# Transposed input, 64x64 value tiles, row sums by ones, undivided projections and a token-row FFN in an eight-core attention layer

**Profiler page.** How to read it: one execution, slowest core, us unless ns; L and a number is a source line. 1 busy time by engine, 2 the same in 40 slices (tenths; PEclk the granted TensorE clock), 3 DMA queues, 4 the chain that set the end, 5 groups by cost and what they waited for, 6 DMA issues and landing times. The chain is left out here.

```text
span 4175.7 us, 55272 instructions; the slowest of 8 cores (4154.1 to 4175.7 us)
## 1 busy us (share of the span) xinstructions
PE 3137.8 (75%) x19520; PEld 1158.0 (28%) x19520; DVE 1055.3 (25%) x2489; ACT 2313.2 (55%) x2333; POOL 243.8 (6%) x260
## 2 busy tenths in 40 slices
PE   2554659996997899699969978996999789243565
PEld 1322213322333233233223332332332222121232
DVE  2221432211221222122112212221221000174453
ACT  1443017784775677477847756774778589110111
POOL 0111010001001000100010010001000100200000
PEclk9776769997998899799979988997999799565777
DMA  7443321102110211111021102111110000511101
GB/s 220 161 171 122 120 81 53 59 21 72 53 60 17 76 51 41 52 53 60 21 72 54 59 17 76 51 41 52 53 60 21 12 1 1 172 51 61 41 21 41
DMA packets 80354, 262.89 MB, mean 63 GB/s; under 512 B 6242, under 2 KB 40290, under 8 KB 61410
## 3 DMA queue, kind: packets, MB, share of 16 engines
q1 hardware_dynamic: 77282, 242.59, 17.0%
q0 software_dynamic: 2816, 16.78, 1.0%
HBM read 225.27 MB, written 34.08 MB: 62 GB/s over the span
## 5 line engine op out<-in xcount | busy, mean ns | idle before, releaser
L723 ACT ACTIVATE pt_sb<-ps_stB,mhat_sb 128x1024 bf16<-128x1024 f32 x1024 | 1189.4, 1161 | 380.4 <-PE ps_stB L602 380.4
L622 PE MATMUL ps_c<-pt_sb,v_aug 128*65 128x512 bf16 x4096 | 1300.6, 401 | 13.7 <-ACT pt_sb L723 12.9
L723 ACT ACTIVATE pt_sb<-ps_stA,mhat_sb 128x1024 bf16<-128x1024 f32 x1024 | 1190.9, 1163 | 161.7 <-PE ps_stA L602 161.6
L602 PE MATMUL ps_stA<-qT,kT 64*64 64x512 bf16 x4096 | 437.6, 414 | 42.2 <-ACT pt_sb L723 17.6
L602 PE MATMUL ps_stB<-qT,kT 64*64 64x512 bf16 x4096 | 433.1, 410 | 16.3 <-ACT pt_sb L723 1.4
L622 PEld LDWEIGHTS ps_c<-pt_sb,v_aug 128*65 128x65 bf16 x4096 | 292.3, 111 | 510.2 <-issue 507.3
L541 PE MATMUL ps_b<-xf_b,wkv_sb 128*128 128x512 bf16 x1024 | 277.0, 419 | 84.7 <-DMA xf_b<-xT_spill 84.7
L771 DVE TENSOR_SCALAR kpre<-ps_b,bk_sb 128x512 bf16<-128x512 f32 x128 | 96.1, 751 | 726.3 <-PE ps_b L541 726.3
L555 PE MATMUL ps_b<-xf_b,wkv_sb 128*128 128x512 bf16 x1024 | 256.6, 396 | 15.1 <-DVE rk L778 15.1
L602 PEld LDWEIGHTS ps_stA<-qT,kT 64*64 64x64 bf16 x4096 | 133.3, 105 | 456.2 <-issue 443.4
L602 PEld LDWEIGHTS ps_stB<-qT,kT 64*64 64x64 bf16 x4096 | 129.2, 104 | 459.6 <-issue 459.6
(11 more groups left out here) (113 smaller groups left out, 2138.5 us busy)
## 6 DMA issues: line engine op xcount, KB each, us to landing
xf_b<-xT_spill SPq DMA_DIRECT2D x128, 1024.0 KB, 4.8
xst_f<-x_full SPq DMA_DIRECT2D x16, 2048.0 KB, 8.1
xT_spill<-xfT_st POOLq DMA_DIRECT2D x16, 1024.0 KB, 4.6
ctx_spill<-ctx_hp SPq DMA_DIRECT2D x8, 1088.0 KB, 5.9
xo_c<-x_own SPq DMA_DIRECT2D x17, 512.0 KB, 4.1
ctxg<-ctx_spill SPq DMA_DIRECT2D x17, 512.0 KB, 5.0
xst_f<-x_own SPq DMA_DIRECT2D x4, 2048.0 KB, 11.1
out<-xo_c SPq DMA_DIRECT2D x16, 512.0 KB, 2.6
```

Source lines behind the costliest of these rows:

```text
L602: r = pe.matmul(st3[n % 2][half * 64:half * 64 + 64, h, 0:qn], kT2[hp % 2][h * 64:h * 64 + 64, c * 128 + half * 64:c * 128 + half * 64 + 6 ...
L622: r = pe.matmul(ps_c[h][0:65, 0:qn], v3[hp % 2][:, c, h * 65:h * 65 + 65], pt_sb[:, (n % 4) * 1024 + h * qn: (n % 4) * 1024 + (h + 1) * qn ...
L723: act.activation(pt_sb[:, (n % 4) * 1024:(n % 4) * 1024 + 2 * qn] .rearrange("p (b n) -> p b n", b=2), st3[n % 2][:, :, 0:qn], AF.Exp, bia ...
```

**Starting point.**

| what | value |
|---|---|
| median of 3 runs (lowest, highest) | 4179.1 us (4169.9, 4367.51) |
| span of the profiled execution | 4175.7 us |
| cores' spans in it | 4154.1 to 4175.7 us |
| busy: PE, ACT, DVE, POOL | 3137.8, 2313.2, 1055.3, 243.8 us |
| stage A, from the windows | 0 to 400 us |
| K and V of the first pair | to about 560 us |
| head pairs | about 560 to 3600 us |
| FFN stage | about 3610 to 4175 us |
| mean granted clock 1400 to 1800 us | 0.90 |
| first of the 40 slices | 220 GB/s |

**Reference program.**

```python
q, k, v = (h @ W + b for W, b in ...)          # D = 1024, 16 heads of 64
q = q * cos + rotate_half_interleaved(q) * sin  # k likewise
probs = softmax(q @ k.T / sqrt(64))             # S = 8192
ctx = probs @ v
x = layernorm(h + ctx)
x_prev = concat([0, x[:-1]])
xr = mu_r * x + (1 - mu_r) * x_prev             # xk with mu_k
r = sigmoid(xr @ W_r.T)
out = r * (square(relu(xk @ W_k.T)) @ W_v.T)
out = layernorm(x + out)
```

**Modification.** The host gives x transposed by 512-token tiles, the core's own tokens first, with RoPE tables in the same order and weights in the order of use. Q, K, V of the first pair are computed from it while x streams in. The rotation is a VectorE shuffle in place of a matmul. V is projected with tokens on partitions. Values are four 64x64 matmuls in two banks; row sums come from matmuls of the exponentials with ones. A scheduler places every other TensorE task as one piece between units. The gate and the second product of the FFN have tokens on partitions, so the output is not transposed.

```diff
+class Plan:
+    def tasks_of(self, p):      # (key, parts, earliest unit, deadline, after)
+        for i in range(WIN // 8):
+            out.append((("sum", n), 1, 8 * n + 9, 8 * n + 12, []))
+        for q in range(NQT):
+            out.append((("T2", t), 1, e, e + 20, [(("sum", 8 * t + 7), 3)]))
+            out.append((("T1", t), 1, e + 7, e + 22, [(("T2", t), 2)]))
...
+            for kt in range(KT):
+                b = w + 14 * kt
+                out.append((("K", n), 1, b, b + 4, [(("V", n - 1), 1)]))
...
+                out.append((("V", n), 1, b, b + 13, [(back, 1)]))
...
+def value_slots():
+            g = 64 * t + (4 if c < 2 else 5 if c < 4 else c + 2)
...
-                pe.matmul(ps_b6[:, :], rt2_sb[:, :], kpre_sb[n % 2][:, :], ...)
+                dve.stream_shuffle(rot, pre, SWAP)
...
-                    r = pe.matmul(ps_b6[:, :],
-                                  wkv_sb[buf][:, (NCC + cc) * 128:(NCC + cc + 1) * 128],
-                                  xf_b[n % 2][:, cc * 512:(cc + 1) * 512], ...)
+            def v_proj(n, part, parts):
+                for s in range(part * per, (part + 1) * per):
+                    for cc in range(NCC):
+                        r = pe.matmul(g[:, s * 128:(s + 1) * 128],
+                                      xbuf(n)[:, cc * 512 + s * 128:cc * 512 + s * 128 + 128],
+                                      w[:, 2048 + cc * 128:2048 + (cc + 1) * 128], ...)
...
-                for h in range(2):
-                    r = pe.matmul(ps_c[h][0:65, 0:qn],
-                                  v3[hp % 2][:, c, h * 65:h * 65 + 65],
-                                  pt_sb[:, (n % 4) * 1024 + h * qn: ...], ...)
+                for half in range(2):
+                    for h in range(2):
+                        acc = (ps_x, ps_y)[half]
+                        r = pe.matmul(
+                            acc[h * 64:h * 64 + 64, :],
+                            v_sb[p % 2][half * 64:half * 64 + 64,
+                                        c * 128 + h * 64:c * 128 + h * 64 + 64],
+                            pt[half * 64:half * 64 + 64,
+                               n % NR * 1024 + h * 512:n % NR * 1024 + h * 512 + 512], ...)
+            def row_sums(n):
+                for j in range(4):
+                    for odd in range(2):
+                        c = (8 * n + 2 * j + odd) % NR
+                        for h in range(2):
+                            st = (2 * odd + h) * 32
+                            r = pe.matmul(g[st:st + 32, :], ones32_sb[:, :],
+                                          pt[:, c * 1024 + h * 512:c * 1024 + h * 512 + 512],
+                                          ..., tile_position=(0, st))
...
+            for key in plan.prolog:
+                piece(key, 0, 1)
+            for g in range(END):
+                if g < NCH:
+                    scores(g)
+                for n in vat.get(g, ()):
+                    values(n)
+                if g in plan.at:
+                    piece(*plan.at[g])
...
+            for n in range(KT):              # ScalarE: x to bfloat16
+                act.copy(xbuf(n), xst[n % 3]).then_inc(x_cast, 1)
...
+            def gate(j, i):                  # second(j, i) has the same form
+                    r = pe.matmul(ps_m[u % 6][:, :],
+                                  xr_sb[j % 2][:, cc * 512 + s * 128:cc * 512 + s * 128 + 128],
+                                  wr[:, cc * D + half * 512:cc * D + half * 512 + 512], ...)
```

More of the change, by code:

```diff
@@ L16 @@
 NCORE = 8
[L19 to L34, removed]
@@ new lines, with __init__, number, windows @@
+NCC = 8
+HP = 8
+KT = S // 512
+KC = S // 128
+NQT = OWN // 512
+WIN = NQT * KC
+NCH = HP * WIN
+NQU = HP * NQT
+NR = 24
+NXB = 3
+SWAP = [i + 1 if i % 2 == 0 else i - 1 for i in range(32)]
+class Plan:
+    def __init__(self):
+        self.at = {}
+        self.use = {}
+        self.done = {}
+        self.prolog = []
+        self.count = 0
+        for n in range(KT):
+            self.prolog.append(("K", n))
+            if n < NQT:
+                self.prolog.append(("Q", 2 * n))
+                self.prolog.append(("Q", 2 * n + 1))
+            if n > 0 and n % 4 == 0:
+                self.prolog.append(("nK", n // 4 - 1))
+            if n == 5:
+                self.prolog.append(("qb", 0))
+            if n == 6:
+                self.prolog.append(("nQ", 0))
+            self.prolog.append(("V", n))
+        self.prolog += [("nK", 3), ("gT", 0), ("gB", 0)]
+        for key in self.prolog:
+            self.number(key)
+        self.windows()
+    def number(self, key):
+        self.use[key] = self.count
+        self.count += 1
+    def tasks_of(self, p):
+        w = p * WIN
+        out = []
+        for i in range(WIN // 8):
+            n = p * 32 + i
+            out.append((("sum", n), 1, 8 * n + 9, 8 * n + 12, []))
+        for q in range(NQT):
+            t = p * NQT + q
+            e = 64 * (t + 1)
+            out.append((("T2", t), 1, e, e + 20, [(("sum", 8 * t + 7), 3)]))
+            out.append((("T1", t), 1, e + 7, e + 22, [(("T2", t), 2)]))
+        for i in range(4):
+            out.append((("bS", 4 * p + i), 1, w + 20, w + 90 + 12 * i,
+                        [(("bS", 4 * p + i - 1), 1)] if i else []))
+            out.append((("bV", 4 * p + i), 1, w + 20, w + 150 + 12 * i,
+                        [(("bV", 4 * p + i - 1), 1)] if i else [(("bS", 4 * p + 3), 9)]))
+        if p + 1 < HP:
+            for kt in range(KT):
+                n = (p + 1) * KT + kt
+                b = w + 14 * kt
+                out.append((("K", n), 1, b, b + 4, [(("V", n - 1), 1)]))
+                back = ("K", n)
+                if kt < NQT:
+                    for j in range(2):
+                        h = (p + 1) * 8 + 2 * kt + j
+                        out.append((("Q", h), 1, b, b + 8 + j, [(back, 1)]))
+                        back = ("Q", h)
+                out.append((("V", n), 1, b, b + 13, [(back, 1)]))
+            for g in range(4):
+                n = (p + 1) * KT + 4 * g + 3
+                b = w + 14 * (4 * g + 3)
+                out.append((("nK", 4 * (p + 1) + g), 1, b, b + 14 if g < 3 else b + 8,
+                            [(("K", n), 6)]))
+            out.append((("qb", p + 1), 1, w + 8, w + 60, []))
+            out.append((("nQ", p + 1), 1, w + 20, w + 90,
+                        [(("Q", (p + 1) * 8 + 7), 6), (("qb", p + 1), 9)]))
+            out.append((("gT", p + 1), 1, w + 200, w + 235,
+                        [(("nK", 4 * (p + 1) + 3), 4), (("nQ", p + 1), 4)]))
+            out.append((("gB", p + 1), 1, w + 200, w + 245, [(("gT", p + 1), 8)]))
+        else:
+            out.append((("bx", 0), 1, w + 100, w + 230, [(("bV", 4 * p + 3), 30)]))
+        return out
+    def windows(self):
+        todo = []
+        for p in range(HP):
+            todo += self.tasks_of(p)
+        for key in self.prolog:
+            self.done[key] = -100
+        begun = None
+        left = 0
+        g = 0
+        while todo or left:
+            if g % 64 in (4, 5) and g > 8 and g < NCH:
+                g += 1
+                continue
+            if left:
+                nparts = begun[1]
+                self.at[g] = (begun[0], nparts - left, nparts)
+                left -= 1
+                if left == 0:
+                    self.done[begun[0]] = g
+            else:
+                best = None
+                for t in todo:
+                    if t[2] > g or (best is not None and t[3] >= best[3]):
+                        continue
+                    if all(k in self.done and self.done[k] + dl <= g for k, dl in t[4]):
+                        best = t
+                if best is not None and (g % 2 == 0 or best[3] < g or g >= NCH):
+                    todo.remove(best)
+                    self.number(best[0])
+                    self.at[g] = (best[0], 0, best[1])
+                    if best[1] > 1:
+                        begun, left = best, best[1] - 1
+                        g += 1
+                        if g % 2 == 1 and best[3] >= g:
+                            g += 1
+                        while g % 64 in (4, 5) and 8 < g < NCH:
+                            g += 1
+                        continue
+                    self.done[best[0]] = g
+            g += 1
+        self.end = g
@@ new lines, in value_slots, with build_program @@
+def value_slots():
+    at = {}
+    for t in range(NQU):
+        for c in range(KC):
+            g = 64 * t + (4 if c < 2 else 5 if c < 4 else c + 2)
+            at.setdefault(g, []).append(64 * t + c)
+    return at
+def build_program():
+    nc = bass.Bass("TRN2", target_bir_lowering=False)
+    plan = Plan()
+    use, done = plan.use, plan.done
+    vat = value_slots()
+    END = plan.end + 2
+    NUSE = plan.count
+    di = lambda n, sh, dt=F32: nc.dram_tensor(n, sh, dt, kind="ExternalInput").ap()
+    xT_d = di("xT", [KT, 128, NCC * 512])
+    x_own_d = di("x_own", [OWN, D])
```

(200 more changed lines are left out.)

1902 lines of the change are left out of this document (817 added, 1085 removed).

**Outcome.** New time over old: 0.6876, so faster.

The kernel after takes 2876.57 us (median) against 4195.75 us of the kernel before (median of the runs beside it): 0.6876 of the time, 95% interval 0.6841 to 0.691. The ratio leaves out executions in which the cores of one die ran at a lower clock, so it is not quite that of the medians. The profiled execution has a span of 2875.2 us, against 4175.7 before.

The account below looks back on a forecast made before the run. ScalarE's exponentials were taken to limit undisturbed attention, with stalls behind projection pieces. Attention 1792 x 1.20 + 256 x 1.05 = 2420 us, 210 ahead of it and 310 for the FFN sum to 2940 us, range 2800 to 3180.

Parts of the forecast that it names:

- ScalarE is the limit in undisturbed attention, 1.00 us an exponential: Attention before: undisturbed exponentials start 1.00 us apart, so 2048 are a floor of 2048 us; with projections, 18 take 20 us.
- The seams go: Between head pairs ScalarE does 0.37 us in 20; side pieces and a ring of 24 exponentials take these seams away.
- Most of the gain: Claim that taking away the seams in attention, with values allowed to lag, gives most of the gain; no separate size.
- The stall behind each projection, its length less 0.9 us; K 0.9 and V 1.6: Attention after: a piece stalls ScalarE by length less 0.9 us; K 0.9, V 1.6 per 14 units, rest 0.2 a unit.
- Packed values save 0.1 us a unit, the row sums give it back: Attention: values on four quadrants save about 0.1 us a unit; row sums, four passes in eight units, cancel it.
- Ahead of attention 210 us: Stage ahead of attention: 32 MB of x at 220 GB/s take 150 us; with start, last norms and guard 210.
- FFN 310 us: FFN: 768 matmuls 170 us, float32 transposes 35, first loads, norms and mix 45, bubbles and end 60: 310.
- The slower side, packed quadrants drop the clock: Emptier TensorE falls to clock 0.50 and stays: about 2.1 us per side-work unit, kernel some 4750 us; slower: chance 0.03.
- the V term: V projection as 32 short matmuls, 0.096 us each: about 3 us, near 2 if packed; stall 1.6 us per 14 units.

**Why the prediction was right, and where its steps missed.**

The measured outcome is 0.6876 of the time, 1300 us less in the profiled spans. Its largest part is the attention stage, 578 us, and the main cause there: no query tile and no head pair ends with an empty pipeline any more. The kernel before with its seams removed and their work left out, and nothing packed, spent 2412 us in this stage instead of 2961; the change, which does that work between the units, spends 2383. The kernel after with the wide values of before put back, which also does that work between the units, spent 2549. So the seams are worth 412 us with their work kept and 549 without it, and packed values add 166 us to the 412.

The forecast was 2940 us, faster by about 1240; measured 2877, inside the range of 2800 to 3180.

- **ScalarE is the limit in undisturbed attention, 1.00 us an exponential.** Right. In the last pair, without projections, the change starts 96 exponentials in 100 us. With projections between, the prediction read 18 exponentials in 20 us of the kernel before; that is the count of records that touch the window, and the steady pace was 1.18 us a unit. The reading is not a term of its sum.
- **The seams go.** Right in mechanism: ScalarE's standing time fell from 861 to 269 us in a stage that became 578 us shorter. "Most of the gain" is too much: the 412 to 549 us are 32 to 42% of 1300; the stage ahead of attention gave 446 and the FFN 277. A seam was two waits, one under the other. Leaving out only the work between pairs gave 243 us: the next pair's loads, queued behind the context's store, then held ScalarE for 20.34 us, where it had stood 10.51 behind the guard.
- **The stall behind each projection, its length less 0.9 us; K 0.9 and V 1.6.** The rule and K are right, V was mis-sized. A K piece takes 1.83 us and ScalarE stands 0.9 us behind it on average, 0.70 to 1.10 in most cases. For V the prediction had 3 us, or near 2 if packed, which by its own rule is 2.1 or 1.1 of stall, and took 1.6 between them. The 32 matmuls of 128 columns take 1.95 us, 0.061 each and not 0.096, and the stall is 0.9 on average. The price of 0.096 came from a group of four transposes, in which the last one's latency is shared by four only. A unit cost 1.18 us over the seven pairs with projections and 1.06 in the last, against 1.20 and 1.05; the stage 2383 us instead of 2420. The Trainium skill, "TensorE: Matmul & The Clock Gate", section "Wait — 56ns, not 53.3ns?", gives 55.6 ns from start to start for such matmuls at the full clock. An estimate for V by that page is 1.8 us; this trace agrees within 0.1 us (1.89 from its first matmul to the next scores).
- **Packed values save 0.1 us a unit, the row sums give it back.** The first half was mis-sized. Scores to values was 0.34 us before and the two value matmuls some 0.4; now both steps take 0.46 together, some 0.3 less, and the sums cost 1.05 us in eight units, 0.13. From the scores to the values it is 0.34 us with 128x65 values and 0.24 with 64x64 ones. The Trainium skill, "TensorEngine Tiling (Array Packing)", section "Key Properties", says that a change of tiling mode drains TensorE. The two distances are in line with that, as only the 128x65 values change the mode; no run isolates the drain. Packing hardly quickened the steady stretches (1.18 us a unit before, 1.17 after). It made room in TensorE for the work that left the seams: with 128x65 values put back, and even without row sums, the kernel took 3041 us, 165 more, with TensorE busy 97% of a window and 1.27 us a unit.
- **Ahead of attention 210 us.** Mis-sized: 155. The first 144 us moved 265 and 301 GB/s, not 220. The prediction's account of this stage before, "transposes and projects", names its work but not its limit: transposing on the host alone gave the kernel before only 33 us here (568 for 601 us). What filled its first 400 us was the chain of the query projections through ScalarE, VectorE and GpSimd, 8.1 us for each full tile at a low clock without the transposes and 8.5 to 8.9 with them; TensorE waited 129 us for it either way. What remains of the 446 us goes with the queries of seven pairs having moved between the units and with K, V and Q of the first pair running while x streams in; this is read from the traces, and neither was tried alone.
- **FFN 310 us.** 337. The head was mis-sized: from the last exponential to the first gate matmuls it is 76 us (2538 to 2614), the first 32 transposes included, where the prediction had 45 for loads, norms and mix and 35 for all 128 transposes; VectorE waits 79 us in this stage for GpSimd's subtractions (1.33 us each). Without the output transposes alone the stage of before fell from 614 to 512 us: each of 32 blocks had held TensorE for a wait of 1.94 us for VectorE and for the transposes, at the low clock. Of the other 175 us, 88 lie in the head, which was 164 us before (3562 to 3726). They fall together with weights that now load under the last pair and layernorm roots taken four at a time, the rest with six product banks; how these share it stays open.
- **The slower side, packed quadrants drop the clock.** It did not happen: in the last pair TensorE is busy 72% of the time and the granted clock is 1.00, the full 2.4 GHz; it is 0.99 over the stage. The price of 4750 us does not come out of its own 2.1 us a unit either: 1792 units at 2.1 with the other terms kept make about 4550.

The misses were -55, -37 and +27 us, and partly cancelled. The nearness of the total owes something to luck: the V term was taken between two values, and neither was the 0.9 measured.

**What to carry to other kernels.**

Look for the places where the limiting engine stands, and count them over the whole span, before making the steady stretch cheaper: here 32 tile ends, eight of them pair ends, cost 549 us together with their work, and the steady unit cost nearly the same before and after (1.18 and 1.17 us). Work moved out of such seams needs room in the engine that takes it, so a cheaper form of the steady work can be needed (166 us here) without being what quickens the steady stretch. When one wait of a seam is removed, look in the trace for the next one under it, often a load queued behind a store; and a whole side piece of 1.8 to 1.9 us behind a double buffer held the limiting engine 0.9 us on average here; cut in two, its halves held it about 0.2 each, and 86 us came back.

**What the runs showed of the hardware.**

- 32 matmuls of 128 columns, each with its own 128x128 weights, take 1.89 us from the first to the next scores, and eight of 512 columns for as large a product 1.83: with the full clock the short form costs 3% more.
- Exponentials of 128x1024 follow one another by 1.00 us while a record is 1.11 to 1.34 us long; the record grows in an undisturbed stretch and the pace does not change.
- TensorE's clock stayed at 1.00 with 72% busy time in short gaps (0.38 us a unit), and it was 0.52 in a window of the FFN of before in which TensorE waited 1.94 us in every 6. Without the transposes and that wait, the like window had 0.98, and the eight matmuls of a block went from 3.62 to 1.89 us.
- A VectorE mix of 128x512 (`xr_sb`, the same form each time) took 0.74 us in five of its first eight runs in the FFN of the change, and 2.82 while GpSimd added tiles of 128x1024 in float32 (2602 to 2613 us); the last two of eight pairs of mixes ahead of the first gate matmul stood under it. No run tries this alone.
